# GpSimd issues its own loads and stores in two encoder steps, and the mixing stage gets second buffers

### What is the reference?

```python
# x: 1024 x 2048; two encoders (r, i); N = 4 tokens of D = 512; 8 heads of 64
h  = gelu(layernorm(x @ W1.T + b1) * g + be);  s = (h @ W2.T + b2).reshape(B, 4, 512)
q, k, v = s @ Wq.T, s @ Wk.T, s @ Wv.T                       # for r and for i
ar = qr.kr + qi.ki;  ai = qi.kr - qr.ki                      # 4 x 4 per head
w  = softmax(sqrt(ar**2 + ai**2 + 1e-8) * 64**-0.5)
out_r, out_i = w @ vr, w @ vi                                # the "values"
attn = out @ Wo.T + bo;  R, I = attn mixed by int_Wr, int_Wi
# then the interference of the 4 tokens, norm, measurement, post layer,
# concat with x, and three dense layers to y (1024 x 1)
```

### Which lines change?

Who issues, how many buffers, and in what order.

In the last two encoder steps SyncE keeps the loads of Q and K and the first load of V; GpSimd issues every store of `ao` and the next load of `vv` itself after each group (`swap`), two transfers each, and its loop over the two steps is unrolled. In the mixing stage GpSimd's eleven groups alternate between `vv`, `ao` and two new buffers, `vv_b` and `ao_b`. The low parts of the dense layer's first eight chunks move between the rows of the eleventh group. SyncE's order is changed to suit, the first tile's Q and K of group 1 go into `vv` and `ao`, and scores are made in place. In the last mixing stream ScalarE does its softmax before the last four high parts instead of after.

```diff
-POOL_GROUPS = [3, 3, 3, 2]
+POOL_VALUES = 11
...
+        vv_b = place("vv_b", [P, 2, N, P], F32, s0 + 52 * KB)
+        ao_b = place("ao_b", [P, 2, N, P], F32, s0 + 56 * KB)
...
 # SyncE, last two encoder steps
                 item_qk(0, i0, 0, i0)
-                item_v(0, i0, 0)
+                if e == 0:
+                    item_v(0, 0, 0)
...
                 quads_to(14)
-                out_v(i0, 0, i0, 1)
-                quads_to(15)
-                out_v(i0, 1, i0, 2)
                 quads_to(17)
-                out_v(i0, 2, i0, 3)
                 quads_to(19)
-                out_v(i0, 3, i1, 0)
                 item_qk(0, i1, 2, i1)
...
                 quads_to(27)
-                out_v(i1, 0, i1, 1)
                 quads_to(28)
-                r_loads(3, 5)
-                quads_to(29)
-                out_v(i1, 1, i1, 2)
-                r_loads(5, 8)
+                r_loads(3, 6)
                 quads_to(30)
-                out_v(i1, 2, i1, 3)
...
                 quads_to(31)
-                item_out(0, i1, 3, i1 * G + 3)
...
 # SyncE, mixing stage
+            def late_v(tile, g):
+                buffer, loaded = ((vv, v_loaded), (vv_b, v_b_loaded))[(3 * tile + g) % 2]
+                for c in range(2):
+                    sp.dma_start(buffer[:, c, :, :], heads_of(qkv[2 + c, 2, :, tile], g)).then_inc(loaded, 16)
...
             def mix_stream(n):
                 last = n == N - 1
                 mix_quads(0, n, (1,))
                 if n:
                     store_ri(0, n - 1)
+                    late_out(n - 1, 0)
+                    late_v(n - 1, 2)
                 mix_quads(0, n, (2,))
                 if not last:
                     mix_qk(n + 1, 0)
+                mix_quads(0, n, (3,))
                 if n:
                     late_out(n - 1, 1)
-                    item_v(2, n - 1, 2)
-                mix_quads(0, n, (3,))
+                    late_v(n, 0)
...
             own_out(0)
             own_v(2)
+            late_out(BT - 1, 0)
             dense_quads(0, 1, 2)
             store_ri(0, N - 1)
             own_out(1)
             own_v(3)
             dense_quads(0, 2, 4)
-            late_out(BT - 1, 1)
-            dense_quads(0, 4, 5)
             own_out(2)
             own_v(4)
-            dense_quads(0, 5, 6)
+            dense_quads(0, 4, 6)
             own_out(3)
+            late_out(BT - 1, 1)
             dense_quads(0, 6, 8)
             own_out(4)
...
 # GpSimd
+            def swap(it, g):
+                k = it * G + g
+                pool.wait_ge(pv_step, k * 24 + 27)
+                for c in range(2):
+                    pool.dma_start(heads_of(att[0, c, :, it], g), ao[:, c, :, :]).then_inc(ao_put, 16)
+                if k < BT * G - 1:
+                    nit, ng = (k + 1) // G, (k + 1) % G
+                    for c in range(2):
+                        pool.dma_start(vv[:, c, :, :], heads_of(qkv[c, 2, :, nit], ng)).then_inc(v_fetched, 16)
...
-            with pool.Fori(0, 2) as e:
+            for e in range(2):
                 x_lows(c0)
                 for it in (i0, i1):
                     for g in range(G):
-                        values(it, g)
+                        for r in range(8):
+                            value(it, g, r)
+                        swap(it, g)
...
-            for q in range(8):
+            for j in range(POOL_VALUES):
+                for r in range(8):
+                    late_value(j // 3, j % 3, r)
+                    if j == POOL_VALUES - 1 and r % 2:
+                        dense_lows(dense, r // 2)
+            for q in range(4, 8):
                 dense_lows(dense, q)
...
 # ScalarE, a mixing stream
+                if tile is not None and last:
+                    softmax(tile)
                 stream_highs(3)
-                if tile is not None:
+                if tile is not None and not last:
                     softmax(tile)
```

More of the change, by code:

```diff
@@ L256, in build @@
         r_products, r_scored = sem("r_products"), sem("r_scored")
+        qk_b_loaded = sem("qk_b_loaded")
+        v_b_loaded, ao_b_stored = sem("v_b_loaded"), sem("ao_b_stored")
+        v_fetched, ao_put = sem("v_fetched"), sem("ao_put")
         products = sem("products")
@@ L356, in mix_qk, with first_qk @@
             def mix_qk(tile, g):
[L358 to L361, removed]
+                item_qk(2, tile, g, tile + BT, (qk, qk2)[g % 2], (qk_loaded, qk2_loaded)[g % 2], 2)
+            def first_qk():
+                sp.wait_ge(r_products, 2 * BT * G)
+                for w in range(2):
+                    for c in range(2):
+                        sp.dma_start(qk[:, w, c, :, :], heads_of(qkv[2 + c, w, :, 0], 0)).then_inc(qk_loaded, 16)
+                sp.wait_ge(ao_put, BT * G * 32)
+                for w, buffer in enumerate((vv, ao)):
+                    for c in range(2):
+                        sp.dma_start(buffer[:, c, :, :], heads_of(qkv[2 + c, w, :, 0], 1)).then_inc(qk_b_loaded, 16)
             def r_qk(i):
@@ L375, in item_v @@
                     sp.dma_start(vv[:, c, :, :], heads_of(qkv[t0 + c, 2, :, bt], g)).then_inc(v_loaded, 16)
[L377 to L381, removed]
             def heads_of(x, g):
@@ L476, in quads_to @@
                     at = q
-                def out_v(it, g, nit, ng):
-                    item_out(0, it, g, it * G + g)
-                    item_v(0, nit, ng)
                 def r_loads(first, last):
@@ L490, in _ @@
                 quads_to(14)
-                out_v(i0, 0, i0, 1)
-                quads_to(15)
-                out_v(i0, 1, i0, 2)
                 quads_to(17)
-                out_v(i0, 2, i0, 3)
                 quads_to(19)
-                out_v(i0, 3, i1, 0)
                 item_qk(0, i1, 2, i1)
+                quads_to(20)
                 quads_to(21)
                 item_qk(0, i1, 3, i1)
-                quads_to(24)
+                quads_to(23)
+                quads_to(25)
                 r_loads(0, 3)
                 quads_to(27)
-                out_v(i1, 0, i1, 1)
                 quads_to(28)
-                r_loads(3, 5)
-                quads_to(29)
-                out_v(i1, 1, i1, 2)
-                r_loads(5, 8)
+                r_loads(3, 6)
                 quads_to(30)
-                out_v(i1, 2, i1, 3)
-                r_loads(8, 12)
+                r_loads(6, 9)
+                r_loads(9, 12)
                 quads_to(31)
-                item_out(0, i1, 3, i1 * G + 3)
                 r_loads(12, 16)
@@ L579, in unit_load @@
                     sp.dma_start(rl[:, f, c, :, :], src).then_inc(rl_loaded[f], 16)
+            def late_v(tile, g):
+                buffer, loaded = ((vv, v_loaded), (vv_b, v_b_loaded))[(3 * tile + g) % 2]
+                for c in range(2):
+                    sp.dma_start(buffer[:, c, :, :], heads_of(qkv[2 + c, 2, :, tile], g)).then_inc(loaded, 16)
             def late_out(tile, g):
-                item_out(1, tile, g, BT * G + 3 * tile + g)
+                buffer, stored_ = ((ao, ao_stored), (ao_b, ao_b_stored))[(3 * tile + g) % 2]
+                sp.wait_ge(pv_step, (BT * G + 3 * tile + g) * 24 + 27)
+                for c in range(2):
+                    sp.dma_start(heads_of(att[1, c, :, tile], g), buffer[:, c, :, :]).then_inc(stored_, 16)
             def mix_stream(n):
@@ L593, in mix_stream @@
                     mix_qk(n + 1, 0)
+                mix_quads(0, n, (3,))
                 if n:
                     late_out(n - 1, 1)
-                    item_v(2, n - 1, 2)
-                mix_quads(0, n, (3,))
+                    late_v(n, 0)
                 if not last:
                     mix_qk(n + 1, 1)
-                if n:
-                    late_out(n - 1, 2)
-                    item_v(2, n, 0)
                 if n == 1:
@@ L607, in mix_stream @@
                     mix_quads(0, n + 1, (0,))
-                    mix_qk(n + 1, 2)
                 else:
                     dense_quads(0, 0, 1)
-                late_out(n, 0)
-                item_v(2, n, 1)
+                if n:
+                    late_out(n - 1, 2)
+                    late_v(n, 1)
                 if not last:
+                    mix_qk(n + 1, 2)
                     mix_qk(n + 1, 3)
@@ L619, in _ @@
             sp.wait_ge(stored[0], LAST_UNITS + 16 * 2 * N + 16)
-            sp.wait_ge(r_products, 2 * BT * G)
-            for g in range(3):
-                mix_qk(0, g)
+            first_qk()
+            item_qk(2, 0, 2, BT, back=2)
             for b in range(BT):
                 sp.wait_ge(stored[b], 16 * STEPS * 3 * N + 16)
-            item_v(2, 0, 0)
             mix_qk(0, 3)
+            late_v(0, 0)
+            late_v(0, 1)
             for n in range(N):
@@ L738, in x_lows, with value, heads_of, late_value @@
                     low(c0 + 2 * k, 2 * k % RING, a_hi[:, k, :], a_lo[:, k, :])
-            def value(it, g, r, k=None, weights=sm[:, 4]):
+            def value(it, g, r):
```

(75 more changed lines are left out.)

### What does the profiler show before the change?

The page is one execution under the profiler, slowest core; times in us unless marked ns, Lnnn a source line. Parts: engine busy times, 40 slices in busy tenths (PEclk is TensorE's granted clock), DMA queues, the critical chain, the costliest instruction groups (busy, mean ns, idle before and its releaser), DMA issues.

```text
span 3256.6 us, 37011 instructions
## 1 busy us (share of the span) xinstructions
PE 2930.6 (90%) x12768; PEld 2375.9 (73%) x12768; DVE 1405.3 (43%) x1650; ACT 959.3 (29%) x1550; POOL 1365.1 (42%) x1280
## 2 busy tenths in 40 slices
PE   8989999989998989899998897898773698989998
PEld 6878887878887778688777686777662577766676
DVE  0130121121021665412276456678765486755615
ACT  3253213243312234310224230033220334334224
POOL 7545426545525037161206456026766244444200
PEclk9999999999999999999999998999886899999999
DMA  8768757767756775764876676567753855554221
GB/s 263 242 191 247 228 177 252 244 199 240 231 185 214 233 225 172 218 197 149 266 215 204 196 237 199 168 213 242 225 189 99 258 178 188 191 156 141 75 83 48
DMA packets 467302, 641.37 MB, mean 197 GB/s; under 512 B 42049, under 2 KB 199745, under 8 KB 466626
## 3 DMA queue, kind: packets, MB, share of 16 engines
q1 hardware_dynamic: 357824, 442.08, 44.1%
q10 hardware_dynamic: 108290, 197.11, 18.4%
q0 software_dynamic: 1024, 0.07, 0.1%
HBM read 462.39 MB, written 176.72 MB: 196 GB/s over the span
## 4 chain that ended last, share of the span: by engine, by line
PE 51%; POOL 19%; DMA 11%; issue 9%; DVE 5%; SPq 3%; ACT 2%; POOLq 0%; ACTq 0%; DVEq 0%
PE ps L1341 16%; PE ps L1342 16%; PE ps L1343 16%; POOL pv L752 7%; POOL pv L756 5%; DMA vv<-qkv_scratch 4%; POOL ao L758 3%; DMA raw<-enc_w 2%; DMA w_lo<-late_lo_scratch 2%; DMA qk<-qkv_scratch 1%; SPq L353 1%; POOL w_lo L711 1%; POOL strength L785 1%; POOL a_lo L711 1%; PE ps L1538 1%
## 5 line engine op out<-in xcount | busy, mean ns | idle before, releaser
L930 ACT ACTIVATE w_hi<-raw 128x512 fp32r<-128x512 f32 x780 | 485.0, 630 | 1523.0 <-PE ps L1343 1132.3
L1341 PE MATMUL ps<-a_hi,w_hi 128*128 128x512 f32 x1456 | 590.7, 406 | 113.5 <-ACT w_hi L930 61.8
L1341 PE MATMUL ps<-w_hi,a_hi 128*128 128x512 f32 x1568 | 618.3, 394 | 38.5 <-DMA w_lo<-enc_lo_scratch 13.5
L1342 PE MATMUL ps<-w_lo,a_hi 128*128 128x512 f32 x1568 | 614.7, 392 | 0.0
L1343 PE MATMUL ps<-w_hi,a_lo 128*128 128x512 f32 x1568 | 614.6, 392 | 0.0
L1342 PE MATMUL ps<-a_lo,w_hi 128*128 128x512 f32 x1456 | 578.4, 397 | 0.0
L1343 PE MATMUL ps<-a_hi,w_lo 128*128 128x512 f32 x1456 | 577.9, 397 | 0.0
L711 POOL TENSOR_TENSOR w_lo<-raw,w_hi 128x512 fp32r<-128x512 f32 x312 | 405.0, 1299 | 384.2 <-ACT w_hi L930 382.2
L1341 PEld LDWEIGHTS ps<-a_hi,w_hi 128*128 128x128 f32 x1456 | 281.1, 193 | 182.0 <-issue 96.7
L1341 PEld LDWEIGHTS ps<-w_hi,a_hi 128*128 128x128 f32 x1568 | 297.0, 189 | 112.2 <-issue 27.9
L752 POOL TENSOR_TENSOR pv<-sm,vv 128x512 f32<-128x512 f32 x128 | 147.0, 1148 | 476.6 <-DVE sm L1777 362.6
(11 more groups left out here) (169 smaller groups left out, 3330.1 us busy)
## 6 DMA issues: line engine op xcount, KB each, us to landing
raw<-enc_w SPq DMA_DIRECT2D x560, 256.0 KB, 3.5
enc_lo_scratch<-w_lo SPq DMA_DIRECT2D x280, 256.0 KB, 3.6
w_lo<-enc_lo_scratch ACTq DMA_DIRECT2D x280, 256.0 KB, 3.0
qkv_scratch<-stage ACTq DMA_DIRECT2D x192, 256.0 KB, 2.6
w_lo<-late_lo_scratch ACTq DMA_DIRECT2D x184, 256.0 KB, 3.4
qk<-qkv_scratch SPq DMA_DIRECT2D x160, 256.0 KB, 5.9
raw<-xs SPq DMA_DIRECT2D x96, 256.0 KB, 3.8
late_lo_scratch<-pre_lo SPq DMA_DIRECT2D x72, 256.0 KB, 3.4
```

Source lines behind the costliest of these rows:

```text
L930: act.activation(dst, raw[:, j, 0:width], ACT.Identity).then_inc(hi_done, 1)
L1341: pe.matmul(out, lh, rh, start=start, stop=False)
L1342: pe.matmul(out, lh, rl, start=False, stop=False)
```

### What were the times without the change?

| | before |
|---|---|
| time, median of 3 | 3255.14 us (3250.4 to 3258.64) |
| the profiled execution's own time | 3258.4 us |
| span of the profile | 3256.6 us |
| mean granted clock | 0.954 |
| PE busy | 2930.6 us (90%) |
| DVE / ACT / POOL busy | 1405.3 / 959.3 / 1365.1 us |

### Did it help?

The kernel now needs 3.7% less time.

The kernel after takes 3133.47 us (median of four runs, 3128.45 to 3137.24), the kernel before 3256.11 us beside it: a ratio of 0.9625, 95% interval 0.9606 to 0.9644, about 122 us faster. The forecast was 3178 us with a range from 3135 to 3228 us, so the direction was right and the gain, forecast at 77 us, was too small by 45.

A forecast was written before the change was run, and what follows sets the result against it. The prediction took TensorE, held up at a few places by single-buffered attention values, as the bound. It summed 47 + 10 + 20 = 77 us, from 3255 to 3178 us, with a range from 3135 to 3228 us.

The forecast's parts named there:

- the encoder steps, taken as 20 us: Last two encoder steps: SyncE stops waiting for GpSimd; of TensorE's 30.2 us lost to late weights, 20 us counted as gain.
- mostly while TensorE had work: Encoder steps: SyncE's 336.3 us of waits on output stores were said to fall mostly while TensorE was not idle.
- the restart of the second half: Dense product's second half: it also needs attention outputs of VectorE's own groups; TensorE waited 10.7 us for the outputs.
- 57 us said: Mixing stage and dense part: 47 us at the second half's restart plus 10 us from waits for high parts.
- 47 us for the dense part: Second half of the dense product: gain nearer VectorE's 47 us of waits for V than 63 us.
- 10 us for high parts that come late: Mixing stage: of 37.1 us of waits for high parts, 10 us counted, from loads queued behind the value groups.
- almost wholly: Mixing stage: TensorE's 52.1 us wait for GpSimd's first low part of the dense product should close nearly completely.
- VectorE's own groups as the bound: Second half of the dense product: outputs of VectorE's groups, which waited 46.8 us for V, limit the gain.
- 2 us for each transfer: Encoder steps: GpSimd's issue cost for the first step's 32 transfers, absorbed by its 68.8 us wait for x.
- the way to a slower kernel: Encoder steps: over 4 us per transfer makes values overrun, about 3290 us; slower by over 0.3% given 0.07.
- The rival: fewer transfers on SyncE, not fewer waits: Encoder steps: the cost was SyncE's carrying 62 more transfers, its issue time and queue; raised in the experiments, no chance given.

### Why was the prediction wrong?

**The main cause of the result.** The kernel is 122 us faster chiefly because SyncE's one queue no longer stands still for GpSimd. In the last two encoder steps that is worth 65.8 us by the start of the mixing stage (2117.0 to 2051.2 us in the profiles): with SyncE's sixteen waits for the values put back into the new kernel, and no transfer with them, the mixing stage began at 2116.8 us again and the kernel took 3198.9 us. Of the rest, 59.5 us come between there and the end of the first dense part, from double buffers, the new order of SyncE's queue and the low parts between the rows; with the encoder steps alone changed, that stretch stayed at 476.6 us (477.9 before) and the kernel took 3195.6 us. Of these parts only the low parts were tested by themselves.

**The step that failed: the encoder steps, taken as 20 us and measured as 65.8.** The prediction said that SyncE's waits for the output stores were spent "mostly while TensorE had work", took from all of TensorE's waits there the one row for weights that came late, 30.2 us, and counted two thirds of it. Its 336.3 us of such waits were moreover those of two stages: 141.2 us of them lie in the encoder steps and 195.1 in the mixing stage. Three things were left out. First, the same queue also carries Q and K for VectorE's scores. VectorE works in order, so a late Q or K holds up the evictions and low parts behind it: SyncE stood 17.1 us, VectorE 15.20 for the loads behind that, and TensorE 12.66 for a low part; another 7.5 us went to late evictions, and both are gone. They were in the same view as the 30.2 us, under VectorE's name. With the waits put back there is again such a chain, 26.3 us of SyncE, 35.94 us of VectorE, 35.96 us of TensorE. Secondly, the one row was well under half of what TensorE lost: all its waits from 1240 to 2117 us add up to 76.6 us, as does length less busy time, and in the same work after to 25.5 us, 51.1 us less. Of that, 25.0 us are late weights (30.2 to 5.2), so even there 20 was a little low; 20.2 us are VectorE's; 5.4 us are the wait for the first attention outputs, 10.7 us before, which the prediction had put at the restart of the second half. Thirdly, after the longer waits the matmuls ran at a lower granted clock: 0.93 on the mean in the fourth step before, 0.98 after (1.0 is the level of 2.4 GHz, 0.5 that of 1.2), 8.2 us less for the same matmuls. Idle time and clock of all of the stretch were the right price.

**The mixing stage and the dense part: 57 us said, 59.5 measured, but not from the same terms.** That the sums agree is luck. The prediction took 47 us for the dense part, bound by VectorE's waits for V, and 10 us for high parts that come late. Measured are 39.8 us (133.5 to 93.7) and 19.7 us in the streams (344.4 to 324.7). In the streams TensorE's waits for high parts fell from 37.1 to 4.8 us: three of the four came just after SyncE had stood 25.6, 19.2 and 24.7 us for GpSimd's output, the same fault as above, again counted too low; 11.5 us of it came back as waits for low parts from DRAM. The dense part gave less than 47 us: GpSimd's first low parts, whose wait of 52.1 us should have closed "almost wholly", still hold TensorE for 22.7 us, and a wait of 14.1 us for the last low part of the weights is nearly as before (15.4).

**VectorE's own groups as the bound.** The prediction said that they and their stores, not the low parts, would set the restart of the second half. VectorE's waits of 46.8 us for V are wholly gone, but the gain wasn't theirs alone. With the low parts put back behind the eleventh group, TensorE's longest wait for one went from 10.7 to 30.6 us and the stretch got 13.0 us longer in the profiled run. The stored outputs count as well: in the new kernel ScalarE's queue stands from 2442.8 to 2448.95 us until all of them are stored, in front of the load for which TensorE waits 14.1 us. How much of the 14.1 us is theirs was not tested. The median of the kernel with the low parts put back was 3147.5 us, its runs from 3134 to 3158 us, so the size of that term in the whole time stays open.

**What GpSimd pays.** The prediction allowed 2 us for each transfer that GpSimd issues and named 4 us as the way to a slower kernel. GpSimd issues one in under 0.8 us. The lines of its issues in the kernel after, 1240 to 2040 us (count, busy us and mean ns, idle before):

```profile
L766 POOL DMA_DIRECT2D att_scratch<-ao x29 | 22.5, 777 | 4.6 <-POOL ao L797 4.1 <-issue 0.4
L770 POOL DMA_DIRECT2D vv<-qkv_scratch x28 | 21.0, 754 | 3.8 <-issue 3.8
```

That is 43.5 us, over both steps, of an engine that between them still waits 59.4 us for the next chunk of x (68.8 before). So the way to a slower kernel was not taken.

**The rival: fewer transfers on SyncE, not fewer waits.** For stores it is ruled out. Sixty-four stores of 256 KB more on SyncE's queue, without any wait, left the time at 3126.9 us and the start of the mixing stage at 2051.2 us. Sixty-four transfers from DRAM to DRAM, which held the queue for 221 us while they were issued, brought the loss back (the mixing stage began at 2117.9 us, the kernel took 3191.5), though the weight loads behind them landed nearly as fast once issued (4.4 us in the median, 4.2 without). These runs fit a plain reading: what matters is how long the queue stands before a load that somebody needs, whatever it stands for. Loads of V put back on SyncE's queue without the waits were not tried.

The Trainium skill, in "Trainium Kernel Development and Optimization", section "Key Constraints", says that issuing from several engines at once only saves the sequencer's issue time. By that rule, as an estimate, the gain of moving the transfers to GpSimd would be at most the 39 us that SyncE took to issue them; measured are 65.8, and a run that restores the waits alone takes all of them back, so here the measurement decides: the wait that goes with the issue counts too. In "DMA: Bandwidth & Descriptors", section "Anatomy of one DMA — SWDGE (gpsimd) path", it says that DMA engines do not wait on semaphores and that the issuing sequencer does so before dispatch; the trace agrees, in that SyncE's own queue is what stood the 26.3 us for GpSimd.

### What carries over to other kernels?

A store that waits for a slow engine should be issued where its wait hurts nobody: by the engine that makes the data, if it can, and not in a queue that also feeds the others. To price such a wait, don't look only for the row that names the late weights: take the busy engine's whole idle time in the stretch and its clock, and follow what each load behind the wait releases, other engines' in-order work included. Where one run can mean two things, put back the wait without the transfer, and the transfer without the wait.

### What was not expected of the hardware?

The issue of a transfer can itself hold a queue for long: 256 KB from DRAM to DRAM in 512-byte pieces took SyncE 3548 ns to issue in the median (up to 7955), the same amount from on-chip memory 664 ns. Those transfers had the four tokens as their outermost dimension, the stores the 128 partitions; no run tells whether this or the memory at the other end makes the difference.
